# Finding an edge's place by a marked maximum instead of a multiplication and a sum

**Profiler page.** One profiled execution on the slowest core, in us unless ns is written; L12 is line 12 of the kernel. 1 busy time (PEld: TensorE's weight loads), 2 busy tenths in 40 slices (PEclk: granted clock), 3 DMA queues, 4 the chain that ended last, 5 costly groups with the idle time before them and its releaser, 6 DMA issues.

```text
span 2845.9 us, 38972 instructions
## 1 busy us (share of the span) xinstructions
PE 2422.7 (85%) x7439; PEld 1055.5 (37%) x7439; DVE 2277.2 (80%) x4586; ACT 556.6 (20%) x1926; POOL 1928.0 (68%) x2014
## 2 busy tenths in 40 slices
PE   5899999958998899998998887888888888888886
PEld 2377777723333333333333332222222222222222
DVE  7799999947788788888878876777777777877776
ACT  2366666611111111111111111000000000000000
POOL 1035655667777777777777765777777777777775
PEclk9899999979999999999999998999999999999999
DMA  4211111047777888887777775777777777777776
GB/s 127 86 51 43 43 42 35 25 119 238 239 243 242 243 248 243 242 242 241 242 243 242 246 233 175 232 230 229 229 229 229 234 232 231 230 229 229 229 231 188
DMA packets 201168, 553.80 MB, mean 195 GB/s; under 512 B 41583, under 2 KB 44612, under 8 KB 201122
## 3 DMA queue, kind: packets, MB, share of 16 engines
q0 software_dynamic: 146272, 457.16, 54.5%
q1 hardware_dynamic: 40810, 70.49, 7.7%
q10 hardware_dynamic: 14040, 25.61, 2.4%
HBM read 499.04 MB, written 54.07 MB: 194 GB/s over the span
## 4 chain that ended last, share of the span: by engine, by line
PE 36%; issue 23%; DVE 16%; POOL 13%; DMA 8%; DVEq 2%; ACT 1%; POOLq 0%; ACTq 0%; SPq 0%
PE bank L814 27%; POOL row_ring L592 12%; DMA row_ring<-support,staged_index 7%; PE bank L652 6%; DVE work L1105 3%; DVE acc L1113 2%; PE bank L770 2%; DVE acc L914 2%; POOL sorted_units L570 1%; DVE stats L884 1%; DVE work L1061 1%; DVE row_ring L1026 1%; DVE work L1055 1%; DVEq L1117 1%; DVE place L1030 1%
## 5 line engine op out<-in xcount | busy, mean ns | idle before, releaser
L592 POOL DMA_INDIRECT row_ring<-support,staged_index x1740 | 1665.8, 957 | 563.7 <-issue 496.4
L814 PE MATMUL bank<-row_ring,work 128*128 128x512 f32 x3480 | 1752.2, 619 | 313.2 <-DVE work L1105 152.5
L1113 DVE TENSOR_TENSOR acc<-bank,acc 128x512 f32 x1740 | 1202.7, 691 | 451.9 <-PE bank L814 398.8
L814 PEld LDWEIGHTS bank<-row_ring,work 128*128 128x128 f32 x3480 | 581.4, 190 | 1423.7 <-DVE work L1105 754.1
L1105 DVE TENSOR_SCALAR work<-iota,local_row,weight 128x128 f32<-128x128 f32 x1752 | 646.1, 370 | 1.2 <-issue 1.1
L1369 ACT COPY staged_index<-row_index 128x3 int32 (+1 forms) x584 | 111.8, 192 | 1731.4 <-PE bank L814 1725.2
L652 PE MATMUL bank<-wt,hidt 128*128 128x512 f32 (+1 forms) x784 | 392.0, 615 | 1.1 <-ACT hidt L1218 0.9
L570 POOL DMA_INDIRECT sorted_units<-unit_out,dest_now x221 | 232.9, 1054 | 193.4 <-ACT dest_now L1321 130.7
L1331 ACT ACTIVATE work<-work,row_ring 125x52 f32<-125x52 f32 x850 | 203.7, 324 | 97.9 <-DVE work L1055 97.8
L652 PEld LDWEIGHTS bank<-wt,hidt 128*128 128x128 f32 (+1 forms) x784 | 151.3, 199 | 175.2 <-issue 173.4
L770 PE MATMUL bank<-work 125*128 125x104 f32 x1700 | 205.9, 276 | 5.2 <-ACT work L1331 3.7
(11 more groups left out here) (119 smaller groups left out, 664.4 us busy)
## 6 DMA issues: line engine op xcount, KB each, us to landing
row_ring<-support,staged_index POOLq DMA_INDIRECT x1740, 3.8
xin<-in_x SPq DMA_DIRECT2D x96, 256.0 KB, 2.8
support<-sup ACTq DMA_DIRECT2D x96, 256.0 KB, 3.5
x<-xin SPq DMA_DIRECT2D x48, 256.0 KB, 3.7
xin<-x SPq DMA_DIRECT2D x48, 256.0 KB, 4.2
out<-xin SPq DMA_DIRECT2D x48, 256.0 KB, 3.9
sorted_units<-unit_out,dest_now POOLq DMA_INDIRECT x221
sorted_units<-zeros SPq DMA_DIRECT2D x3, 612.5 KB, 10.7
```

The lines of the kernel that those rows point to most:

```text
L592: g.indirect_dma_start(rows[j][:], None, support[ly.n], bass.IndirectOffsetOnAxis(ap=staged_index[:, j:j + 1], axis=0))\
L814: mm(bank[4 + j % 4][:], sel[:, j, :], rows[j][:], start=True, stop=True).then_inc(ly.summed, 1)
L1113: v.tensor_tensor(at, bank[4 + j % 4][:], at, ALU.add).then_inc(ly.added, 1)
```

**Timings so far.**

| what | value |
|---|---|
| time, median of 3 runs | 2847.52 us (2845.12 to 2849.73) |
| span of the profiled execution | 2845.9 us |
| TensorE busy over the span | 2422.7 us (85%) |
| VectorE busy over the span | 2277.2 us (80%) |
| 298 to 322 us (sorting): TensorE, VectorE, ScalarE, GpSimd busy | 22.63, 21.95, 14.05, 12.90 of 24.00 us |
| 640 to 1700 us (layer 0's edges): TensorE, VectorE, GpSimd busy | 957.18, 862.92, 803.62 of 1060.00 us |

**Computes.**

```python
edge_index = jnp.stack([src, dst])
h = jnp.maximum(_layernorm(x), 0.0)
# layer 0: sum over edges of h[dst] * weight, by src; then times weight0.T
x = x + _L0_gnn_ref(h, edge_weight, L0_gnn_weight, src, dst)
h = jnp.maximum(_layernorm(x), 0.0)
# layer 1: support = h @ weight1; relu(sum over edges of support[dst] * weight, by src)
x = x + _L1_gnn_ref(h, L1_gnn_weight, edge_weight, edge_index)
```

**Change tried.** The matrix `before`, which counts in the rank matmul the edges in earlier partitions of the same column, gets 16384 on its diagonal. So an edge's own tile holds its place plus 16384, and every other tile holds a count below 16384. VectorE takes the maximum over the 49 tiles straight from PSUM, where it had multiplied the bank by the one-hot matrix into SBUF and summed the product. The low bits that `places` masks are not touched by 16384; the column index is reduced by 16384/128 = 128 as it is converted to float. The rank bank and the one-hot matrix are now released by the reduction (`placed`). One `affine_select` is added among the constants at the start.

```diff
@@ -89,10 +89,12 @@
 TABLE_ROWS = 3 * ZW * P // UROW
 TW = TILES + 1
 MASKS = 6
+OWN = 16384
 assert EP * EC == EDGES and BLOCKS * BC == EC and GROUPS * GC == BC
 assert EARLY + BT * BLOCKS == TILES + 1 and EARLY % 4 == 0 and 2 * COUNTING + 4 <= BLOCKS
 assert COUNTING + 3 + (UCOLS + 1) // 2 == EARLY
 assert EP * BC // UNIT + TILES <= 2048
+assert BLOCK_UNITS * UNIT < OWN and OWN % (P * UNIT) == 0
 assert BODY % U == 0 and SPAN == 6 * H and PARTS == 4 and 2 * BODIES + 1 == TILES and SPREAD_CHUNKS <= CHUNKS
 assert OH % 2 == 0 and ZW % ZR == 0 and SPILL + BLOCKS * BLOCK_UNITS <= TABLE_ROWS
 assert EP * BC + TILES * (UNIT - 1) <= BLOCK_UNITS * UNIT and TCHUNKS * CHUNK_UNITS <= TABLE_ROWS
@@ -186,7 +188,6 @@
         pcol_i = sb("pcol_i", [EP, BC], I32)
         prow = [sb(f"prow{h}", [EP, BC], F32) for h in range(2)]
         pcol = [sb(f"pcol{h}", [EP, BC], F32) for h in range(2)]
-        ranked = [carve(EP, [GC, TILES], F32) for h in range(2)]
         col_count = sb("col_count", [P, BLOCKS, TW], F16)
         units_i = sb("units_i", [TILES, BLOCKS], I32)
         units_f = sb("units_f", [TILES, BLOCKS], F32)
@@ -264,7 +265,6 @@
         w0t_ready = sem("w0t_ready")
         w0_copied = sem("w0_copied")
         rank_ready = sem("rank_ready")
-        ranked_done = sem("ranked_done")
         placed = sem("placed")
         place_steps = sem("place_steps")
         perm_steps = sem("perm_steps")
@@ -318,7 +318,7 @@
         fin_stored = [sem(f"fin_stored{j}") for j in range(4)]
 
         FILLS = 14
-        CONSTANTS = 17
+        CONSTANTS = 18
 
         def wait_alone(eng, signal, value):
 
@@ -562,7 +562,9 @@
             g.memset(chunk_limit[:, TILES - 2:TILES - 1], float(SPREAD_CHUNKS - H)).then_inc(constants, 1)
             g.memset(tile_after_neg[:, TILES:TW], 0.0).then_inc(constants, 1)
             g.memset(tile_chunks[:, TILES:TW], 0.0).then_inc(constants, 1)
-            pool.wait_ge(constants, CONSTANTS)
+            pool.wait_ge(constants, CONSTANTS - 1)
+            g.affine_select(out=before[:], in_=before[:], compare_op=ALU.not_equal, fill=float(OWN), base=0,
+                            pattern=[[1, EP]], channel_multiplier=-1).then_inc(constants, 1)
 
             def scatter(b, h):
                 wait_alone(pool, units_out, b * 2 + 2)
@@ -574,7 +576,7 @@
 
             def zero_onehot(b):
 
-                wait_alone(pool, ranked_done, b * GROUPS + GROUPS)
+                wait_alone(pool, placed, b * GROUPS + GROUPS)
                 g.tensor_copy(acc[:, bass.ds(b * ZW, ZW)].rearrange("p (z w) -> p z w", z=ZR), zeros_wide)\
                     .then_inc(onehot_zeroed, 1)
 
@@ -749,7 +751,7 @@
                 no = (GROUPS * h + gr) % 2
                 group = b * GROUPS + gr
                 if not isinstance(b, int) or group >= 2:
-                    pe.wait_ge(ranked_done, group - 1)
+                    pe.wait_ge(placed, group - 1)
                 at = bank[4 + no]
                 mm(at[0:EP, 0:GC * TILES], before[:], onehot[:, bass.ds(group * GC * TILES, GC * TILES)],
                    start=True, stop=False)
@@ -1023,11 +1025,9 @@
                 no = (GROUPS * h + gr) % 2
                 group = b * GROUPS + gr
                 dve.wait_ge(rank_ready, group + 1)
-                v.tensor_tensor(ranked[no][:], bank[4 + no][0:EP, 0:GC * TILES].rearrange("p (k t) -> p k t", k=GC),
-                                onehot[:, bass.ds(group * GC * TILES, GC * TILES)]
-                                .rearrange("p (k t) -> p k t", k=GC), ALU.mult).then_inc(ranked_done, 1)
-                dve.wait_ge(ranked_done, group + 1)
-                v.tensor_reduce(place[:, gr * GC:(gr + 1) * GC], ranked[no][:], AX.X, ALU.add).then_inc(placed, 1)
+                v.tensor_reduce(place[:, gr * GC:(gr + 1) * GC],
+                                bank[4 + no][0:EP, 0:GC * TILES].rearrange("p (k t) -> p k t", k=GC), AX.X, ALU.max)\
+                    .then_inc(placed, 1)
 
             def places(b, h):
 
@@ -1043,7 +1043,7 @@
                                        op0=ALU.bitwise_and, op1=ALU.bitwise_or).then_inc(place_steps, 1)
                 v.tensor_copy(prow[h][:], prow_i[:]).then_inc(place_steps, 1)
                 dve.wait_ge(place_steps, b * 5 + 5)
-                v.tensor_copy(pcol[h][:], pcol_i[:]).then_inc(prep, 1)
+                v.tensor_scalar(pcol[h][:], pcol_i[:], float(OWN // P), None, ALU.subtract).then_inc(prep, 1)
                 dve.wait_ge(prep, b + 7)
 
             def operands(b, h, gr):
```

**Forecast.** VectorE was taken as the sorting loop's tighter engine, with TensorE next at 23.2 us a block. 2.0 us less per block over 16 periods makes 32 us, passed through whole: 2815 us, range 2803 to 2830 us.

**Effect.** New time over old: 0.9895, so faster.

The kernel after the change took 2813.78 us (median of 4 runs, 2812.35 to 2819.73), the kernel before 2846.97 us beside it. The ratio is 0.9895, with a 95% interval of 0.9884 to 0.9907: 33.2 us faster, where 2815 us had been predicted. The profiled execution after has a span of 2818.0 us (before: 2845.9 us); it is the slowest of the four runs.

What follows compares the result with a forecast made beforehand.

Steps and rivals of the forecast that it cites:

- TensorE as the new limit: Sorting stage: VectorE's block falls to about 22 us, below TensorE's 23.2 us, so TensorE limits and not all 3.3 us is gained.
- 23.4 us forecast for the block: Sorting stage: a block goes from 25.4 to about 23.4 us, 2.0 us less, or 32 us over 16 periods.
- The forecast's bound of 42 us: Sorting stage: the most that could be gained over 16 periods, if every block took TensorE 22.8 us.
- The maximum from PSUM as cheap as the sum from SBUF: VectorE's reduction of 490 elements in the sorting stays at about 0.66 us when it reads PSUM.
- the rival that it might take twice as long: Maximum from PSUM takes twice 664 ns and holds the bank longer: about 2850 us, no gain; no separate chance given.
- Less loss by slow matmuls after the longer hole: TensorE's matmuls after the longer hole took 4.51 us, the same ones later 3.60; that loss goes with the hole.
- 3.3 us of VectorE's work: Sorting stage: five VectorE multiplications of 0.66 us are removed from each block.
- something that might leave a hole: VectorE's conversion at a block's end, sometimes stretched to 1576 ns, may still leave TensorE a short hole.
- The gain passing through whole: What follows the sort waits for its end, so the sorting's whole gain reaches the kernel's time.

**Why the prediction was right.**

The main cause of the measured 33.2 us: in the stage that sorts the edges, VectorE's series of small steps at the end of each block left TensorE dry for 1.4 to 2.4 us, and the change shortened VectorE's block until TensorE, busy for 343.5 of 345.0 us, became the limit. A block went from 25.38 to 23.24 us, 16 times. But the multiplication's own time was only part of that. A multiplication put back into the kernel after cost 13.2 us (one of the same size on SBUF operands) to 18.9 us (the very one of before, with a later release of the bank). With GpSimd's zeroing copy moved off the block's end, the kernel before reached 2823.6 us, 23.4 us less, with all its multiplications. So the rest is that after the change the copy no longer fell on the small conversions there.

- TensorE as the new limit, at 23.2 us a block, and 23.4 us forecast for the block: right. Measured 23.24 us. VectorE, its waits for TensorE left out (36.6 of 345 us), needed 20.8 us a block, where about 22 us were forecast. The forecast's bound of 42 us took 22.8 us a block for TensorE, a figure that no trace here shows. With half of layer 0's product left out in the sorting, the kernel after took 2777.2 us, 36.6 us less; the same cut gained 13.5 us in the kernel before.
- The maximum from PSUM as cheap as the sum from SBUF: right, 659 against 664 ns, which also disposes of the rival that it might take twice as long.
- Less loss by slow matmuls after the longer hole: right, and larger than the forecast suggests. TensorE's busy time for the same matmuls fell by 13.1 of the 34.2 us that the 16 periods became shorter. From 200 to 500 us the product's matmuls went from 651 to 592 ns, and the granted clock in the sorting from 0.96 in the mean (of 2.4 GHz, so with stretches at its lower level, 1.2 GHz) to 1.00. Behind the hole of 2.41 us the product took 4.51 us; behind one of 1.37 us in the same trace, and behind holes of 0.31 to 0.75 us in the traces after and with the copy moved, it took 3.60 us.
- 3.3 us of VectorE's work as the whole of what the change takes away there: this step was incomplete. VectorE's old block also held 1.48 us by which GpSimd's copy stretched two conversions of places. The prediction saw the stretch (1576 ns) only as something that might leave a hole; it went away as a whole. With the copy moved by itself, the kernel before took 23.4 us less. That the change would shift the copy was not foreseen, and how much it would have gained with the copy still on the conversions, no run shows. That the middle of the forecast came so near is in this part luck.
- The two parts do not add up. Both run into TensorE's 23.2 us: the copy's move gave 23.4 us alone and nothing after the change; the multiplication's removal gave 33.2 us alone, but only about 10 us with the copy moved in both kernels (10 us by the ratios to the kernel before, 0.9919 and 0.9883; 11.3 us by the start of the first gather, 583.0 and 571.7 us; the times themselves, 2823.6 and 2819.5 us, come from two sessions in which the kernel before took 2847.1 and 2851.2 us). A forecast that had added both would have been too low in time.
- The gain passing through whole: nearly. From the last conversion of places to the first gather the time grew by 3.6 us. GpSimd works through its remaining scatters there almost without a pause, and had 33 instructions left in place of 31, as its scatters in the sorting took 1204 ns each in place of 1053.

The Trainium skill, page "SBUF — State Buffer", section "SBUF: two separate sides", says that VectorE and GpSimd share one pair of ports, which is locked for a whole instruction: a VectorE instruction in a mode that takes both ports, or with two SBUF inputs beside a GpSimd instruction that reads SBUF, and a GpSimd instruction shut each other out, the first to start has the ports, and the other is blocked and not slowed. In size and end the trace agrees: a conversion of 0.19 us took 1.85 us and ended within 0.06 us of the copy. In order it does not: by the records the conversion started 0.57 us ahead of the copy, and the operand of the kernel after 0.31 us ahead, and both were held up all the same. Whether the records of GpSimd start too late or something else held VectorE first, and whether the conversion runs in such a mode, no run shows.

Open is the share of VectorE's wait for the multiplication's end ahead of the sum (starts 0.70 us apart, where others are 0.58 apart). Moving the sum behind the operands gave 16 us, but it took the copy off the conversions as well, and with sum and copy both moved the time was 2837 us, not better. Why the runs of that last kernel lie between 2827 and 2840 us is also open, and so is why GpSimd's scatters take longer after the change.

**What to carry to other kernels.**

When two engines hand work to and fro, look at the step where the fuller one has run dry, and ask which small instruction there takes longer than its twins; a third engine's copy may be on it. Before crediting a gain to the instruction that was removed, put one back that nobody needs: here a multiplication of the same size returned 13 of 33 us. And take the next engine's unbroken block of work from the timeline as the bound: it gave 23.2 us, and the block came out at 23.24.

**What the runs showed of the hardware.**

- A GpSimd copy of 128x1225 (1.22 us) stretched a VectorE conversion of 125x50 from 0.19 to 1.85 us, and in the kernel after an operand of 125x1280 with both inputs in SBUF, started 0.31 us ahead of the copy, took 2.88 us where others took 1.48. With the copy moved in the kernel before, the conversions took at most 291 ns.
- The length of GpSimd's scatters changed with edits to VectorE's work alone: 1053 ns in the mean before and 1204 ns after the change, 1398 ns with a multiplication of two SBUF operands added, 1177 ns with one that reads PSUM, and 1180 ns in the kernel before with only the sum issued later. That VectorE's SBUF operands are the reason was not isolated, and the last figure speaks against them as the only one.
- Where in a block GpSimd's copy falls moved this kernel by 23 us with the same work on every engine, and small reorderings move it: a sum issued later changed it without touching GpSimd.
